# Where the turnings stand between the f32 products: ten runs of three instead of 21 places in ones and twos

## The diff under test

The table of places is rewritten. The key is the number of the pair behind which the turnings stand, the entries are the tiles that they turn; each tile is turned five times in both tables, in the same order of tiles. Nothing else differs: the products, the scans, the loads, the waits and the last body's extra turnings are as they were.

```diff
-INSERT = {0: (-2,) * 3, 1: (-2,) * 2, 2: (-1,) * 2, 3: (-1,) * 2, 4: (-1,), 7: (0,) * 2, 8: (0,) * 2, 9: (0,),
-          10: (1,) * 2, 11: (1,) * 2, 12: (1,), 15: (2,), 16: (2,), 17: (2,), 18: (2,), 19: (2,), 20: (3,) * 2,
-          21: (3,) * 2, 22: (3,)}
+INSERT = {0: (-2,) * 3, 2: (-2,) * 2 + (-1,), 4: (-1,) * 3, 7: (-1,) + (0,) * 2, 9: (0,) * 3, 11: (1,) * 3,
+          13: (1,) * 2 + (2,), 17: (2,) * 3, 19: (2,) + (3,) * 2, 21: (3,) * 3}
```

## The program it belongs to

```python
# layer 0
e = x + par * (diag * x @ W)                 # users and items with their own par, diag, W
h = adj @ (adj.T @ e)
x = layernorm(x + layernorm(h) * gamma + beta + x)
# layer 1
mask = adj != 0
rank = cumsum(mask, axis=1)
deg = rank[:, -1:]
k = minimum(deg, 100.0)
pos = rank - (deg - k)
w = mask * where(pos > 0, 0.5 ** (k - pos), 0.0)
x = layernorm(x + w @ (x @ weight) + bias)
```

## Where the time went without the edit

| | us |
|---|---|
| time, median of 3 runs | 674.4 (671.18 to 675.65) |
| the profiled execution | 673.04 |
| its span in the trace | 671.1 |
| PE busy | 656.4 (98%) |
| DVE busy | 463.7 (69%) |
| ACT busy | 369.6 (55%) |
| L1018 waiting for L578, from 60 to 245 us | 8.7 in 6 waits |

### Its profile

One profiled execution on the slowest core, in us unless ns is written; L12 is line 12 of the kernel. 1 busy time (PEld: TensorE's weight loads), 2 busy tenths in 40 slices (PEclk: granted clock), 3 DMA queues, 4 the chain that ended last, 5 costly groups with the idle time before them and its releaser, 6 DMA issues.

```text
span 671.1 us, 17812 instructions
## 1 busy us (share of the span) xinstructions
PE 656.4 (98%) x7541; PEld 392.6 (59%) x7541; DVE 463.7 (69%) x500; ACT 369.6 (55%) x517; POOL 24.3 (4%) x59
## 2 busy tenths in 40 slices
PE   8999999999999999799999999999999999999996
PEld 5665555555555455577765555666566666555566
DVE  5989999999999998423336562863624615668885
ACT  2465656566665566766667676231411412577773
POOL 2001000000001000000000000000000000000000
PEclk9999999999999999999999999999999999999999
DMA  8999999999999999889999999999999997735502
GB/s 363 424 422 419 419 421 417 391 416 416 407 428 397 428 391 425 319 314 380 379 381 356 374 377 385 415 401 381 404 418 410 409 401 322 297 105 203 181 2 79
DMA packets 32834, 239.53 MB, mean 357 GB/s; under 512 B 3344, under 2 KB 3728, under 8 KB 12176
## 3 DMA queue, kind: packets, MB, share of 16 engines
q1 hardware_dynamic: 29328, 225.67, 84.1%
q10 hardware_dynamic: 3456, 13.11, 4.8%
HBM read 224.35 MB, written 14.42 MB: 356 GB/s over the span
## 4 chain that ended last, share of the span: by engine, by line
PE 91%; DVE 4%; ACT 2%; issue 1%; POOL 0%; ACTq 0%; DVEq 0%; POOLq 0%
PE psum L717 25%; PE psum L544 23%; PE psum L671 16%; PE psum L578 8%; PE psum L737 5%; PE psum L742 5%; PE psum L575 4%; PE psum L685 2%; DVE halves L1030 1%; DVE halves L1018 1%; DVE halves L1132 1%; ACT w_bytes L843 1%; PE psum L638 1%; PE psum L524 1%; PE psum L649 0%
## 5 line engine op out<-in xcount | busy, mean ns | idle before, releaser
L717 PE MATMUL psum<-adj,t 128*64 128x256 f32 x1600 | 207.4, 379 | 1.1 <-ACT t L872 1.1
L843 ACT ACTIVATE w_bytes<-psum,odd 128x512 f32 (+1 forms) x200 | 129.7, 685 | 89.6 <-PE psum L578 88.0
L544 PE MATMUL psum<-adj,e_now 128*64 128x512 f32 x640 | 170.8, 593 | 0.1
L717 PEld LDWEIGHTS psum<-adj,t 128*64 128x64 f32 x1600 | 115.9, 137 | 58.9 <-issue 1.8
L1030 DVE TENSOR_TENSOR_SCAN halves<-halves 128x1280 bf16<-128x1280 bf16 x48 | 137.0, 2854 | 1.7
L1140 DVE TENSOR_SCALAR halves<-adj 128x2560 bf16<-128x2560 f32 x32 | 47.6, 1493 | 74.5 <-DMA adj<-adj_cols 64.2
L671 PE MATMUL psum<-halves,hi_mid 128*64 128x512 bf16 x720 | 90.2, 380 | 1.8 <-DVE halves L1132 1.6
L575 PEld LDWEIGHTS psum<-minus_ident,halves 128*64 128x64 bf16 x960 | 57.9, 110 | 21.9 <-issue 17.9
L578 PEld LDWEIGHTS psum<-big_ident,halves 128*64 128x64 bf16 x960 | 56.3, 110 | 23.0 <-issue 22.3
L575 PE MATMUL psum<-minus_ident,halves 128*64 128x128 bf16 x960 | 65.4, 219 | 0.2 <-DVE halves L1030 0.2
L578 PE MATMUL psum<-big_ident,halves 128*64 128x128 bf16 x960 | 65.5, 219 | 0.0
(11 more groups left out here) (104 smaller groups left out, 610.4 us busy)
## 6 DMA issues: line engine op xcount, KB each, us to landing
adj<-adj_cols SPq DMA_DIRECT2D x80, 1280.0 KB, 8.2
adj<-adj_rows SPq DMA_DIRECT2D x64, 1280.0 KB, 9.3
t<-adj_rows SPq DMA_DIRECT2D x16, 1280.0 KB, 9.7
adj<-w_spill SPq DMA_DIRECT2D x8, 1280.0 KB, 6.0
w_spill<-hi_mid ACTq DMA_DIRECT2D x8, 640.0 KB, 8.3
w_spill<-stage ACTq DMA_DIRECT2D x8, 640.0 KB, 8.6
adj<-row_spill SPq DMA_DIRECT2D x2, 1280.0 KB, 7.3
row_spill<-stage ACTq DMA_DIRECT2D x4, 320.0 KB, 8.7
```

The costliest lines, as they stand in the source:

```text
L544: last = nc.tensor.matmul(bank(c // 2)[low_row:low_row + D, :], e_now[:, r, :], a_slot(j % A_RING)[:, k * CHUNK:(k + 1) * CHUNK], start=fi ...
L717: last = nc.tensor.matmul(h_of(s)[upper * D:(upper + 1) * D, :], t[:, block, :], adj[:, tile % RING, at + c0:at + c1], start=block == 0, s ...
L843: nc.scalar.activation(to, bank(turn_bank(i, n, last_tile)), ACT.Relu, bias=odd[:, int(SINGLE[half]):int(SINGLE[half]) + 1])\
```

## Forecast, written ahead of the run

It took the first pass to be bound by coupled, nearly full VectorE and TensorE: 2.0 us per body over seven bodies is 14 us, which on 674.4 it put at 688.5 us, range 683 to 692.

## Timing with the edit

The edit cost 2.2% of the run time.

The kernel takes 689.1 us after the change (median of 6 runs, 687.84 to 691.64) against 675.1 us before (6 runs, 671.18 to 677.63). The ratio is 1.0217, with a 95% interval of 1.0191 to 1.0242: 2.2% slower. The profiled execution after the change took 688.02 us, with a span of 686.1 us, which is 15.0 us more than the span before. The tables have 19 and 10 places; the 21 of the title also count two places that only the last body uses, and one of the 19, behind pair 0, held three turnings already.

What follows compares the result with a forecast made beforehand.

Steps and rivals of the forecast that it cites:

- a loop through both engines: First pass: VectorE's mask of a half row waits for TensorE's turning two earlier; each turning waits for its scan.
- The forecast of 2.0 us: First pass, each body: VectorE's mask of half row 4 starts at 230.8 instead of 228.73, 2.0 us later.
- The first wait: VectorE before half row 1: turning half row -1 takes 5.4 us, plus 0.2 latency; the mask starts 1.6 us late.
- The second wait: TensorE before half row 2: its first turning, now behind pair 13, must wait for the scan, ending 223.0 instead of 221.44.
- Seven times 2.0 us: Bodies 1 to 7, where half row -1 exists: the delay recurs in each, 14 us in all.
- The half microsecond more in the first body: Body 0: perhaps 0.5 us more on top of the 14 us.
- the second pass simply starts later: Second pass: bound by TensorE, it starts later by the delay of the first pass.
- Runs of three: TensorE's turnings: three in a run cost three times one, so fewer f32/bf16 changes save nothing that shows.
- the way to no slowdown: f32/bf16 changes: 11 fewer runs in 8 bodies at about 0.15 us save 13 us, giving 675 us; within 1%: 0.07.

## Afterwards

### Why the prediction was right

The forecast was 688.5 us with a range of 683 to 692; measured were 689.1 us.

**The cause.** The kernel is slower because the new table finishes the turning of the half row numbered -1 three pairs of f32 products later, behind pair 7 instead of pair 4, and VectorE may not start the mask of half row 1 before that. With that one turning moved in the old table, a body takes 33.36 us instead of 31.87. With the first turning of half row 2 moved from pair 15 to pair 13 as well, and all others in their old places, it takes 33.92, exactly what it takes after the change, and the kernel 685.5 us against 673.8. The second move alone costs 0.47 us a body (678.6 us). So of 2.05 us a body 1.5 come from the first place, and the rest from the second.

**What bounds the first pass.** The prediction took it for a loop through both engines and not for either one's busy time (TensorE 32.1 us of the 33.92, VectorE 30.3). That held: from the mask of half row 4, through the multiplication of half row 5, TensorE's turnings of it, and VectorE's work up to the scan of half row 2, to the turnings of half row 2 that release the next mask of half row 4. The forecast of 2.0 us on top of 31.87 gives about 33.9 us, and the body takes 33.92. The loop was the bound before as well: TensorE stood for 0.30 us in each body until the multiplication of half row 5 was done.

**The first wait.** The mask of half row 1 was said to start 1.6 us late by 5.4 us of products and turnings and 0.2 us of latency. From the first turning of half row -1 to that mask it is 226.13 - 220.49 = 5.64 us, and VectorE sat idle for 1.39 us before the mask. From the start of the multiplication ahead of it to this mask it is 7.26 us (218.87 to 226.13) and was 5.67 (205.55 to 211.22): 1.59 late. The 0.2 us between 1.39 and 1.59 are two overlaps that are gone: the mask of half row 0 began some 0.1 us before its multiplication ended (206.96 against 205.55 + 1.49 = 207.04) and now begins after it (220.39 against 220.37), and the mask of half row 1 began 0.1 us before the scan ahead of it ended.

**The second wait.** TensorE was said to wait for the scan of half row 2; by the profile it waits 1.24 us there in a body, and 0.44 us before half row 1. Counted from start to start, without the modelled ends of products, the two are 1.40 and 0.61 us, together the 2.0 us by which a body grew. The profile puts most of the first to ScalarE's writing of bytes (6.2 us in 5 waits), but the scan ended within 0.05 us of it and is what the code asks for. With half row 1 turned earlier, the same place waits for the scan by name.

**The sum.** Seven times 2.0 us was 14 us; in the traces the stretch of seven bodies grew by 14.4 us (223.4 to 237.8). The medians differ by 14.0 us (675.1 to 689.1). The half microsecond more in the first body wasn't there: up to its half row 4 the kernel after was 2.6 us late, and its first mask had been 2.8 us late already (17.55 against 14.71). That the number fits to within 0.6 us is partly luck. The span of the profiled execution grew by 15.0 us: 14.4 from the bodies, 2.6 from a slow start that the forecast doesn't have, and 2.0 less behind them, which it doesn't have either.

**What passes on.** That the second pass simply starts later is right but for 2.0 us: from the last body's half row 4 to the end it is 408.2 us instead of 410.2. Before the change TensorE waited 1.8 us early in the second pass (released by nothing that the profile shows, while VectorE's second column mask had sat idle for 7.63 us); after it that wait is absent. The slower first pass also left the DMA engines time, with a share of 0.93 to 0.95 in its stretches against 0.99 to 1.01. That these are cause and effect wasn't tried.

**Runs of three.** The prediction gave the change between f32 and bf16 products no price, and named a hidden one as the way to no slowdown, at 13 us. There is none: with runs of two and three in 12 places, and those two turnings in time, a body took 31.86 us against 31.87 and the kernel 676.1 us against 673.8 (ratio 0.9988 to 1.0036). In its profile the last body was 1.9 us longer than before, with 1.1 us of waiting for a load; the six bodies ahead of it were not. Three odd turnings take 0.67 us in a run, three times one. In the trace before, three even turnings took 1.34 us, 24 steps of two small products each, 56 ns a step, and an odd turning alone, with a change on either side, took 0.22 us (220.04 to 220.26), four such steps. The Trainium skill, "TensorE: Matmul & The Clock Gate", in the section "Wait — 56ns, not 53.3ns?", gives 55.6 ns from start to start for 128 columns at the high clock. By that figure four steps are 0.22 us too, an estimate that leaves nothing for the two changes, and the trace agrees.

**A slip.** The price of that alternative was worked out with 11 fewer runs a body. The tables differ by 9, which would have made it 11 us. And 674.4 + 14 is 688.4, not 688.5, which changes nothing.

### What to carry to other kernels

Where two engines hand two buffers back and forth, a table of places has deadlines and release times: the last use of a buffer frees the other engine, and the first use must not come before the other engine is done. Walk the loop from one release to the next, with durations from the timeline, before moving anything; here one small turning of 30, moved by three places, cost 1.5 us in every body, and grouping by itself cost nothing. When a profile names a releaser, look whether another one ended within a tenth of a microsecond of it, and let the code's wait decide. Where ends are modelled, compare starts: a wait of 0.30 us in every body stood in no list.

### What the runs showed that was not expected

**The start has two lengths.** TensorE begins with seven bf16 products and goes on with small f32 products, the same in every kernel. In four of the six profiled kernels these ran at about half the rate until about 16 us: a group of six took 0.53 us after the change and 0.29 before. One product took 418 ns against 272 at the median, and the weight load beside it 331 ns against 190. VectorE's first mask began at 17.55 us in those four, and at 14.71 and 14.03 us in the kernel before and in the one with both turnings moved. The granted clock reads 1.00 from 5 to 13 us in both cases, so the clock's row doesn't show it, and the cause stays open. The Trainium skill, "TensorE: Matmul & The Clock Gate", in the section "What's actually happening", says that the same kernel starts with a different number of slow products from run to run; the traces agree so far as the start of one and the same prologue differed by about 3 us between profiles, but whether these products ran at the low clock they don't show.

**A dip of the clock.** In the kernel with only half row -1 late, TensorE's granted clock was 0.77 from 293 to 296 us and 0.66 from 296 to 299, between the 1.0 of 2.4 GHz and the 0.5 of 1.2 GHz, so part of these stretches was spent at the low level. From 290 to 293 us it had been busy for 2.19 us, and from 293 to 296 it was for 1.65 (the columns are stretch, length, busy time of PE, PEld, DVE, ACT and POOL, granted clock, DMA share and GB/s):

```profile
290.00:293.00 3.00, 2.19 (x16) 0.70 (x16) 0.24 (x1) 2.46 (x5) 0.00 (x0) 1.00 0.37 142
293.00:296.00 3.00, 1.65 (x10) 1.12 (x12) 3.00 (x3) 0.60 (x1) 0.00 (x0) 0.77 0.70 225
296.00:299.00 3.00, 3.00 (x21) 1.89 (x19) 1.68 (x2) 1.17 (x2) 0.00 (x0) 0.66 0.52 217
```

From 283.65 to 293.65 us TensorE was busy for 7.21 us in this kernel, and a wait of 1.7 us ended at 294.35. The kernel before had the same 7.21 of 10 us at the same distance from its last body's half row 4, with a wait of 1.8 us and no dip, and its stretch from the last body's half row 4 to the end was 2.0 us shorter. Why all four timed runs of that kernel (685.99 to 688.66 us) lie some 2 to 5 us above what its bodies account for stays open; in the profiled one it is the slow start (2.7 us) and this stretch (2.0 us).
